# Squares and the fp16 high half of q and k moved from GpSimd to ScalarE, and the fp16 copy of the probabilities made by a casting DMA from GpSimd's queue

## The chip, the core and the metric

The kernel runs on one core of one Trainium2 chip. The metric is device time in microseconds (us) of that core: 1417.48 us before the change, the median of three runs. Five engines matter: TensorE (PE, with its weight loads shown as PEld), VectorE (DVE), ScalarE (ACT), GpSimd (POOL), and SyncE (SP), which issues the DMAs.

## What is computed

One transformer block over 8 batches of 512 tokens of width 128, with 16 heads of width 64 and a mixture of experts:

```
mod  = silu(c) @ wmod                      # shift, scale and gate, twice
h    = layernorm(x) * (1 + ca) + sa;  h = rmsnorm(h) * norm_w
q, k, v = h @ Wq, h @ Wkv
q, k = head_rmsnorm(q), head_rmsnorm(k)    # x / norm(x) per head, times (gamma+1)*8
sim  = tanh(q k^T / 50) * 50 / 8
out  = softmax(sim) @ v @ Wo
x    = x + ga * out
h    = layernorm(x) * (1 + cb) + sb
x    = x + gb * (routed experts, 4 of 16, plus 2 shared)(h)
```

## The kernel before

All five engines run the same list of slots, one for each head of each batch: `run` (L365) goes over batches b = -1 to 7 and heads h = 0 to 15, batches 2 to 5 in a hardware loop, and then drains. s = 16 b + h counts heads. Each engine has its own `slot(b, h)`, and in it the work of many stages is written out in a fixed order, each looking ahead or behind by its own number of heads. An engine takes its instructions strictly in that order, and waits on counting semaphores where it needs another engine. So what sets the order of the work around the change is this list written by hand.

The path of one head, with the slot in which each part is done (h is the slot at hand):

- PE projects q and k of head group and token tile "h + 12" into bank M6 (L689), and ACT copies them to `qk` (L508). One such tile holds four heads' q and k for 128 tokens, 128x512.
- The squares of tile "h + 11" go to `sq`. In slots b = -1 and b = 0 up to the 27th tile ACT makes them from PSUM in slot h + 12 (L513). The other 101 are made by POOL (L427). DVE sums them per head (L990, `ss`).
- POOL multiplies k by gamma (L431), and DVE finds inverse roots of the sums by integer arithmetic and Newton steps on small tiles of 4 to 36 columns (`inverse_root`, L909 to 924, called at chosen places between the larger DVE instructions).
- For tile "h + 7" POOL multiplies q and k by those roots (L457), copies the result as fp16 to the high half of `qks` (L462) and subtracts it to get the fp16 low half (L466).
- PE transposes tile "h + 5" (L647) into M6, and ACT copies it to `QK` (L499). SP swaps halves of k by DMA into `KS` (L406, L407).
- PE makes the scores of head s + 1 in two halves (L613, L614). ACT applies tanh (L480) and, in the same or next slot, exp in place in `pr` (L489), 128x1024 at a time. `pr` has two buffers.
- When both halves of head s have their exp, POOL makes `ph`, the fp16 copy of the probabilities, 128x2048 (L438). DVE subtracts to get the low half `pl` (L1019). PE then multiplies `ph` and `pl` with V one slot later (L628 to L630), and DVE divides (L1030, L1032).
- V of tile "h + 8" is projected into M6 (L709), ACT makes its fp16 high half `Vh` (L530), DVE its low half `Vl` (L1001). M6 is free for the next transposes only when `Vl` is done.
- In slots 6 to 14 of each batch the feed-forward part of the batch before runs beside this: PE `gate_up` into bank M7 (L790, L791), ACT tanh (L572), DVE two products for each half (L1047, L1053), PE `spread` (L798), DVE `hj` (L1015), one expert pair a slot. In slots 0 to 5 DVE does layer norms, residuals and the routing (L1203 to L1277).

Order of an ACT slot: tanh of the gate, `QK` copy (L499), second half of exp (L489), `qk` copy (L508), tanh of the scores, first half (L480), `Vh` (L530), tanh, second half (L480), pair output copy (L555, odd slots), first half of exp of the next head. Order of a DVE slot: first gate half, sum of squares (L990), second gate half, `Vl`, `hj`, `pl` (L1019), the division of the head before; the small steps stand between. Order of a POOL slot: squares (L427), key product (L431), `ph` (L438), root product (L457), high half (L462), low half (L466).

Of the kernel before, what the change touches and what calls it, by code (L numbers as in the profile page):

```python
# [29 lines left out]
ALU = mybir.AluOpType  # L30
# [7 lines left out]
HEADS = 16  # L38
# [15 lines left out]
LN_EPS = 1e-5  # L54
RMS_EPS = 1.1920928955078125e-07
NORM_MIN = 1e-12
SQUARES_ACT = HEADS + 11
RING = 2 * GH
UPPER = -4096
ROUTE_SCALE = 2.5  # L60
# [6 lines left out]
def block_kernel(nc, x, wqkv, wo, wg, wu, wd, wr, gq, gk, nw, ebias, cT, wmod, out):  # L67
    ctx = ExitStack()
    with ctx:
# [255 lines left out]
        hQ_rdy = sem("hQ_rdy")  # L325
        h2_split = sem("h2_split")
        sqa_d = sem("sqa_d")
        sq_d = sem("sq_d")
        kg_d = sem("kg_d")
        qn_d = sem("qn_d")  # L330
        qhi_d = sem("qhi_d")
        qlo_rdy = sem("qlo_rdy")
        phi_d = sem("phi_d")


        l_gu, l_cb = sem("l_gu"), sem("l_cb")
# [7 lines left out]
        def live(b, h, ahead=0):  # L344

            return not isinstance(b, int) or 0 <= HEADS * b + h + ahead < LAST

        def act_squares(b):

            return isinstance(b, int) and b < 1  # L350

        def batch(b):
            return not isinstance(b, int) or 0 <= b < NB
# [33 lines left out]
        with nc.Block() as block:  # L387
# [24 lines left out]
            @block.gpsimd  # L412
            def _(pool):
                def slot(b, h):
                    i, s = h % GH, HEADS * b + h
                    if live(b, h, 11):

                        par, g, t = ((h + 11) // GH) % 2, (h + 11) % HEADS // GH, (h + 11) % NT
                        a = s + 11
                        hold(pool, qk_ev, a + 1)  # L420
                        if first(b, 0) and a == 0:
                            pool.wait_ge(gam_rdy, 1)
                        if act_squares(b):
                            pool.wait_ge(sqa_d, a + 1)
                        else:
                            hold(pool, ss_rdy, a)
                            nc.gpsimd.tensor_tensor(sq[:], qk[:, par, t].rearrange("p r n -> p (r n)"),  # L427
                                                    qk[:, par, t].rearrange("p r n -> p (r n)"),
                                                    ALU.mult).then_inc(sq_d, 1)
                            pool.wait_ge(sq_d, a + 1 - SQUARES_ACT)  # L430
                        nc.gpsimd.tensor_tensor(qk[:, par, t, 1], qk[:, par, t, 1], gam[:, GW * g:GW * g + GW],  # L431
                                                ALU.mult).then_inc(kg_d, 1)
                    if live(b, h):

                        hold(pool, exp_d, 2 * s + 2)
                        if not isinstance(b, int) or s >= 2:
                            hold(pool, o_ps, s - 1)
                        nc.gpsimd.tensor_scalar(ph[:, h % 2].rearrange("p a q -> p (a q)"),  # L438
                                                pr[:, h % 2].rearrange("p a q -> p (a q)"),
                                                1.0, 0.0, ALU.mult, ALU.add).then_inc(phi_d, 1)  # L440
                    if h == 3 and batch(b + 1):

                        if live(b, h, 12):
                            hold(pool, qk_ps, HEADS * b + h + 13)
                        pool.wait_ge(hQ_up, b + 2)
                        nc.gpsimd.tensor_tensor(hQ[1][:], aux[:], upQ, ALU.subtract).then_inc(hQ_rdy, 1)
                    if h == 5 and batch(b - 1):

                        pool.wait_ge(h2_up, b)
                        nc.gpsimd.tensor_tensor(h2[1][:], h2T[:], up2, ALU.subtract).then_inc(h2_split, 1)  # L450
                    if live(b, h, 7):

                        par, t, a = ((h + 7) // GH) % 2, (h + 7) % NT, s + 7
                        pool.wait_ge(hn_rdy, (GROUPS * b + (h + 7) // GH) + 1)
                        pool.wait_ge(kg_d, a + 1)
                        v = qk[:, par, t].rearrange("p r (h d) -> p (r h) d", d=DH)
                        nc.gpsimd.tensor_tensor(v, v, hn[:, t * 2 * GH:(t + 1) * 2 * GH].unsqueeze(2)  # L457
                                                .to_broadcast((P, 2 * GH, DH)), ALU.mult).then_inc(qn_d, 1)
                        hold(pool, qn_d, a + 1)
                        if live(b, h, 5):  # L460
                            hold(pool, t_ps, s + 5 + 1)
                        nc.gpsimd.tensor_scalar(qks[:, (h + 7) % 2, :, 0, :],  # L462
                                                qk[:, par, t].rearrange("p r (h d) -> p (r h) d", d=DH),
                                                1.0, 0.0, ALU.mult, ALU.add).then_inc(qhi_d, 1)
                        pool.wait_ge(qhi_d, a + 1)
                        nc.gpsimd.tensor_tensor(qks[:, (h + 7) % 2, :, 1, :],  # L466
                                                qk[:, par, t].rearrange("p r (h d) -> p (r h) d", d=DH),
                                                qks[:, (h + 7) % 2, :, 0, :], ALU.subtract).then_inc(qlo_rdy, 1)
                run(pool, slot)

            @block.scalar
            def _(act):
# [18 lines left out]
                def slot(b, h):  # L491
# [10 lines left out]
                    if live(b, h, 12):  # L502

                        par, a = ((h + 12) // GH) % 2, s + 12
                        act.wait_ge(qk_ps, a + 1)
                        if not isinstance(b, int) or a >= 8:
                            act.wait_ge(qlo_rdy, a - 8 + 1)
                        nc.scalar.activation(qk[:, par, i].rearrange("p r n -> p (r n)"), proj_banks(b)[0][:],  # L508
                                             ACT.Copy).then_inc(qk_ev, 1)
                        if isinstance(b, int) and a < SQUARES_ACT:  # L510
                            if a:
                                act.wait_ge(ss_rdy, a)
                            nc.scalar.activation(sq[:], proj_banks(b)[0][:], ACT.Square).then_inc(sqa_d, 1)  # L513
                    if h == 3 and batch(b + 1):

                        act.wait_ge(hQ_up, b + 2)
# [4 lines left out]
                    if tile:  # L521
                        gate(b, tile, 1)
                    tanh(b, h, 0)
                    if live(b, h, 8):

                        g, a = (h + 8) % HEADS // GH, s + 8
                        act.wait_ge(v_ps, a + 1)
                        if h == 8:
                            act.wait_ge(rV_rdy, b + 2)
                        nc.scalar.activation(Vh[:, i, GH * g:GH * g + GH, 0:DH],  # L530
                                             proj_banks(b)[1][:, 0:GW].rearrange("p (h d) -> p h d", d=DH), ACT.Copy,
                                             scale=rV[:, i:i + 1]).then_inc(v_ev, 1)
                    if tile == 0:
                        gate(b, tile, 1)
                    tanh(b, h, 1)
                    if h == 4 and batch(c):

                        act.wait_ge(x2_ps, b)
                        nc.scalar.activation(h2T[:], M7[:], ACT.Identity, scale=modC[:, 4:5],
                                             bias=modC[:, 3:4]).then_inc(h2_rdy, 1)  # L540
# [44 lines left out]
            def _(pe):  # L585
# [47 lines left out]
                def slot(b, h):  # L633
# [38 lines left out]
                    if live(b, h, 12):  # L672
# [4 lines left out]
                            pe.wait_ge(hQ_rdy, b + 2)  # L677
                        if first(b, 0):
                            if live(b, h, 11):
                                pe.wait_ge(sqa_d, s + 12)  # L680
                        elif live(b, h, 5):
                            pe.wait_ge(t_ev, s + 5 + 1)
                        elif live(b, h, 7):
                            pe.wait_ge(v_evac, s + 8)
                        elif live(b, h, 11):
                            pe.wait_ge(qk_ev, s + 12)
# [8 lines left out]
                    if live(b, h, 8):  # L695
# [6 lines left out]
                                pe.wait_ge(v_evac, s + 8)  # L702
                        elif live(b, h, 12):
                            pe.wait_ge(qk_ev, s + 13)
                            if isinstance(b, int) and s + 12 < SQUARES_ACT:
                                pe.wait_ge(sqa_d, s + 13)
                        elif live(b, h, 5):
                            pe.wait_ge(t_ev, s + 6)
                        mm3(proj_banks(b)[1][:, 0:GW], part(hV, slice(i * P, (i + 1) * P)),  # L709
# [174 lines left out]
            def _(dve):  # L884
# [71 lines left out]
                def slot(b, h):  # L956
# [26 lines left out]
                    if live(b, h, 11):  # L983

                        par, t = ((h + 11) // GH) % 2, (h + 11) % NT
                        if act_squares(b):
                            dve.wait_ge(sqa_d, s + 11 + 1)
                        else:
                            dve.wait_ge(sq_d, s + 11 + 1 - SQUARES_ACT)
                        V.tensor_reduce(ss[:, par, t, :], sq[:].rearrange("p (h d) -> p h d", d=DH),  # L990
                                        AX_X, ALU.add).then_inc(ss_rdy, 1)
                    between(b, h, 1)
# [22 lines left out]
                        V.tensor_tensor(hj[:, tile % 2, :], hb[:], M7[:], ALU.mult).then_inc(hj_rdy, 1)  # L1015
                    if live(b, h):

                        dve.wait_ge(phi_d, s + 1)
                        V.tensor_tensor(pl[:, h % 2], pr[:, h % 2], ph[:, h % 2], ALU.subtract).then_inc(plo_rdy, 1)  # L1019
                    between(b, h, 5)  # L1020
                    if live(b, h, -1):
# [296 lines left out]
```

## Time and profile before

| what | value |
|---|---|
| runs, us | 1418.35, 1417.48, 1409.81 (median 1417.48) |
| span of the profiled execution, first to last instruction | 1408.9 us |
| time of that execution as a whole | not listed; the three runs lie 0.9 to 9.5 us above the span |
| busy DVE / PE / POOL / ACT | 82% / 75% / 70% / 61% of the span |
| granted TensorE clock, mean | 0.910 |
| DMA engines | 22 GB/s over the span, mostly idle |

The span has three parts: a prologue up to 80 us, in which weights are loaded and split; eight batches of heads from 80 to 1348 us, of some 163 us each where the feed-forward part runs beside them; and a tail to 1409 us, in which the last feed-forward part runs alone. "Busy" includes the time in which an instruction has started but is held by something that is not shown as a wait.

### The profile page before, as it was taken

The numbers are of one execution on the slowest core, as the hardware profiler recorded it, in microseconds if no ns is written. First come the engines' busy times: TensorE is split into PE (matmuls) and PEld (weight loads), VectorE is DVE, ScalarE is ACT, GpSimd is POOL, SyncE is SP. The second block draws the span as 40 slices with busy tenths as digits, with TensorE's granted clock in tenths as the row PEclk, the third lists the DMA queues.
The fourth block names the chain that finished last, engine by engine and source line by source line (L and its number), as shares of the span: only waits on it lengthen the run. The fifth ranks groups of instructions, "written<-read, shape, count | busy, mean of one in ns | idle before, by whom it ended". The sixth has DMA issues, their size and how long they took to land. (4 is left out here: it accounts for less than half of the span.)

```text
span 1408.9 us, 29317 instructions
## 1 busy us (share of the span) xinstructions
PE 1053.4 (75%) x10662; PEld 745.3 (53%) x10662; DVE 1156.9 (82%) x2125; ACT 859.5 (61%) x1172; POOL 990.1 (70%) x773
## 2 busy tenths in 40 slices
PE   3567778578786887778786778868877688777867
PEld 2444455466555664556554565546645466455544
DVE  5877789998789878998879987998879888688656
ACT  1477886556765766667656667657655576566621
POOL 2687888758986778778777688867778667775210
PEclk9989999889998999999998999989988899889988
DMA  4010001000010001000010000100010000000000
GB/s 166 5 34 16 16 17 31 16 1 17 16 39 16 17 12 30 16 16 17 17 40 16 2 16 19 39 16 17 3 30 16 16 16 17 19 13 16 16 16 7
DMA packets 19675, 30.43 MB, mean 22 GB/s; under 512 B 2112, under 2 KB 14400, under 8 KB 19392
## 3 DMA queue, kind: packets, MB, share of 16 engines
q1 hardware_dynamic: 19520, 28.40, 7.3%
q8 instruction: 92, 1.51, 0.5%
q14 instruction: 63, 0.52, 0.1%
HBM read 9.52 MB, written 2.10 MB: 8 GB/s over the span
## 5 line engine op out<-in xcount | busy, mean ns | idle before, releaser
L438 POOL TENSOR_SCALAR ph<-pr 128x2048 f16<-128x2048 f32 x128 | 248.2, 1939 | 260.1 <-ACT pr L489 259.8
L1019 DVE TENSOR_TENSOR pl<-pr,ph 128x2048 f16<-128x2048 f32 x128 | 316.7, 2474 | 4.2 <-POOL ph L438 4.2
L489 ACT ACTIVATE pr<-pr 128x1024 f32<-128x1024 f32 x256 | 270.4, 1057 | 0.0
L480 ACT ACTIVATE pr<-S 128x1024 f32<-128x1024 f32 x256 | 261.3, 1024 | 4.5 <-DVE pl L1019 4.5
L628 PE MATMUL O<-Vh,ph 128*128 128x65 f16 x2048 | 224.0, 203 | 3.3 <-DVE O_sb L1032 3.3
L629 PE MATMUL O<-Vl,ph 128*128 128x64 f16 x2048 | 223.0, 201 | 0.0
L630 PE MATMUL O<-Vh,pl 128*128 128x65 f16 x2048 | 222.7, 202 | 0.0
L466 POOL TENSOR_TENSOR qks<-qk,qks 128x512 f16<-128x512 f32 x128 | 210.2, 1642 | 10.7
L613 PE MATMUL S<-QK 128*128 128x512 f16 x512 | 206.9, 404 | 1.7 <-DMA KS<-QK 1.7
L614 PE MATMUL S<-QK,KS 128*128 128x512 f16 x512 | 204.3, 399 | 0.0
L628 PEld LDWEIGHTS O<-Vh,ph 128*128 128x128 f16 x2048 | 199.9, 103 | 7.8 <-DVE pl L1019 4.3
L629 PEld LDWEIGHTS O<-Vl,ph 128*128 128x128 f16 x2048 | 201.3, 104 | 4.8 <-issue 1.4
L499 ACT ACTIVATE QK<-M 128x1024 f16<-128x1024 f16 x128 | 130.9, 1023 | 118.1 <-PE M L647 115.7
L630 PEld LDWEIGHTS O<-Vh,pl 128*128 128x128 f16 x2048 | 200.7, 103 | 0.0
L457 POOL TENSOR_TENSOR qk<-qk,hn 128x512 f32<-128x512 f32 x128 | 140.1, 1095 | 13.8 <-DVE hn L1115 13.3
L462 POOL TENSOR_SCALAR qks<-qk 128x512 f16<-128x512 f32 x128 | 130.3, 1018 | 25.3 <-POOL qk L457 19.4
L427 POOL TENSOR_TENSOR sq<-qk 128x512 f32<-128x512 f32 x101 | 135.9, 1345 | 9.8 <-DVE ss L990 9.8
L572 ACT ACTIVATE xh<-M 128x256 f32<-128x256 f32 x126 | 48.4, 384 | 150.8 <-PE M L592 145.5
L647 PE MATMUL M<-ident,qks 128*128 128x128 f16 x1024 | 83.8, 228 | 65.8 <-DVE Vl L1001 52.4
L990 DVE TENSOR_REDUCE ss<-sq 128x8 f32<-128x512 f32 x128 | 87.0, 680 | 55.0 <-POOL sq L427 52.4
L431 POOL TENSOR_TENSOR qk<-qk,gam 128x256 f32<-128x256 f32 x128 | 110.3, 862 | 22.5 <-ACT sq L513 7.4
L647 PEld LDWEIGHTS M<-ident,qks 128*128 128x128 f16 x1024 | 67.5, 103 | 85.9 <-issue 56.4
(202 smaller groups left out, 2475.4 us busy)
## 6 DMA issues: line engine op xcount, KB each, us to landing
KS<-QK SPq DMA_DIRECT2D x64, 256.0 KB, 3.6
x_in<-in_x SPq DMA_DIRECT2D x8, 256.0 KB, 2.9
x<-in_x SPq DMA_DIRECT2D x8, 256.0 KB, 3.5
out<-hb SPq DMA_DIRECT2D x8, 256.0 KB, 2.6
pr<-in_wqkv SPq DMA_DIRECT2D x1, 1536.0 KB, 7.0
OT<-in_wg SPq DMA_DIRECT2D x1, 576.0 KB, 10.9
OT<-in_wu SPq DMA_DIRECT2D x1, 576.0 KB, 11.8
wd_sb<-in_wd SPq DMA_DIRECT2D x1, 576.0 KB, 12.8
```

What stands on the lines that cost most here:

```text
L438: nc.gpsimd.tensor_scalar(ph[:, h % 2].rearrange("p a q -> p (a q)"), pr[:, h % 2].rearrange("p a q -> p (a q)"), 1.0, 0.0, ALU.mult, ALU. ...
L457: nc.gpsimd.tensor_tensor(v, v, hn[:, t * 2 * GH:(t + 1) * 2 * GH].unsqueeze(2) .to_broadcast((P, 2 * GH, DH)), ALU.mult).then_inc(qn_d, 1)
L466: nc.gpsimd.tensor_tensor(qks[:, (h + 7) % 2, :, 1, :], qk[:, par, t].rearrange("p r (h d) -> p (r h) d", d=DH), qks[:, (h + 7) % 2, :, 0, ...
L480: nc.scalar.activation(pr[:, k, 2 * u:2 * u + 2, :], S[u][:], ACT.Tanh, scale=QSCALE * QSCALE / SOFTCLAMP).then_inc(tanh_d, 1)
L489: nc.scalar.activation(half, half, ACT.Exp, scale=SOFTCLAMP * DH ** -0.5).then_inc(exp_d, 1)
L613: mm(S[u][:, a, :], QK[:, 1, r, ks], QK[:, 0, r, :], start=True, stop=False)
L614: last = mm(S[u][:, a, :], KS[:, r, ks], QK[:, 0, r, :], start=False, stop=True)
L628: mm(o, ph[:, k % 2, t, qs], Vh[:, t, k, :], start=(t == 0), stop=False)
L629: mm(o[:, 0:DH], ph[:, k % 2, t, qs], Vl[:, t, k, :], start=False, stop=False)
L630: last = mm(o, pl[:, k % 2, t, qs], Vh[:, t, k, :], start=False, stop=(t == NT - 1))
L647: last = nc.tensor.transpose(T16[:, n, :], qks[:, (h + 5) % 2, n].rearrange("p a d -> p (a d)"), ident16[:])
L1019: V.tensor_tensor(pl[:, h % 2], pr[:, h % 2], ph[:, h % 2], ALU.subtract).then_inc(plo_rdy, 1)
```

## The change

- The POOL squares go. ACT makes all 128 squares, from `qk` in SBUF, in its slot h for tile h + 12, between the two tanh of the scores; it waits for its own copy and for DVE's sum of the tile before.
- The fp16 high half of q and k goes from POOL to ACT, as a copy after the second tanh, for tile h + 6 (before: tile h + 7, on POOL). It waits for POOL's root product and for the transposes that free the buffer.
- The low half stays on POOL, and moves from tile h + 7 to tile h + 6, so it follows ACT's copy in the same slot. PE still transposes tile h + 5.
- The fp16 copy `ph` is a DMA of 1 MB in, 0.5 MB out from GpSimd's queue, which casts on the way, with a semaphore for each of the two buffers. POOL's place in the order and its waits before the issue are the same. DVE waits for 16 counts for each copy.
- PE's waits in the prologue slots name ACT's copy where they named ACT's squares.

```diff
 # GpSimd, slot(b, h)
-                        hold(pool, qk_ev, a + 1)
                         if first(b, 0) and a == 0:
                             pool.wait_ge(gam_rdy, 1)
-                        if act_squares(b):
-                            pool.wait_ge(sqa_d, a + 1)
-                        else:
-                            hold(pool, ss_rdy, a)
-                            nc.gpsimd.tensor_tensor(sq[:], qk[:, par, t].rearrange("p r n -> p (r n)"),
-                                                    qk[:, par, t].rearrange("p r n -> p (r n)"),
-                                                    ALU.mult).then_inc(sq_d, 1)
-                            pool.wait_ge(sq_d, a + 1 - SQUARES_ACT)
+                        hold(pool, sqa_d, a + 1)
...
-                        nc.gpsimd.tensor_scalar(ph[:, h % 2].rearrange("p a q -> p (a q)"),
-                                                pr[:, h % 2].rearrange("p a q -> p (a q)"),
-                                                1.0, 0.0, ALU.mult, ALU.add).then_inc(phi_d, 1)
+                        pool.dma_start(ph[:, h % 2], pr[:, h % 2]).then_inc(phi_d[h % 2], 16)
...
-                        hold(pool, qn_d, a + 1)
-                        if live(b, h, 5):
-                            hold(pool, t_ps, s + 5 + 1)
-                        nc.gpsimd.tensor_scalar(qks[:, (h + 7) % 2, :, 0, :],
...
-                        nc.gpsimd.tensor_tensor(qks[:, (h + 7) % 2, :, 1, :],
...
+                    if live(b, h, 6):
+                        par, t, a = ((h + 6) // GH) % 2, (h + 6) % NT, s + 6
+                        pool.wait_ge(qhi_d, a + 1)
+                        nc.gpsimd.tensor_tensor(qks[:, (h + 6) % 2, :, 1, :],
+                                                qk[:, par, t].rearrange("p r (h d) -> p (r h) d", d=DH),
+                                                qks[:, (h + 6) % 2, :, 0, :], ALU.subtract).then_inc(qlo_rdy, 1)
 # ScalarE, slot(b, h)
-                        if isinstance(b, int) and a < SQUARES_ACT:
-                            if a:
-                                act.wait_ge(ss_rdy, a)
-                            nc.scalar.activation(sq[:], proj_banks(b)[0][:], ACT.Square).then_inc(sqa_d, 1)
...
                     tanh(b, h, 0)
+                    if live(b, h, 12):
+                        par, a = ((h + 12) // GH) % 2, s + 12
+                        act.wait_ge(qk_ev, a + 1)
+                        if not isinstance(b, int) or a:
+                            act.wait_ge(ss_rdy, a)
+                        nc.scalar.activation(sq[:], qk[:, par, i].rearrange("p r n -> p (r n)"),
+                                             ACT.Square).then_inc(sqa_d, 1)
...
                     tanh(b, h, 1)
+                    if live(b, h, 6):
+                        par, t, a = ((h + 6) // GH) % 2, (h + 6) % NT, s + 6
+                        act.wait_ge(qn_d, a + 1)
+                        if live(b, h, 4):
+                            act.wait_ge(t_ps, a - 1)
+                        nc.scalar.activation(qks[:, (h + 6) % 2, :, 0, :],
+                                             qk[:, par, t].rearrange("p r (h d) -> p (r h) d", d=DH),
+                                             ACT.Copy).then_inc(qhi_d, 1)
 # VectorE, slot(b, h)
-                        if act_squares(b):
-                            dve.wait_ge(sqa_d, s + 11 + 1)
-                        else:
-                            dve.wait_ge(sq_d, s + 11 + 1 - SQUARES_ACT)
+                        dve.wait_ge(sqa_d, s + 11 + 1)
...
-                        dve.wait_ge(phi_d, s + 1)
+                        dve.wait_ge(phi_d[h % 2], 16 * (PAIRS * b + h // 2 + 1))
                         V.tensor_tensor(pl[:, h % 2], pr[:, h % 2], ph[:, h % 2], ALU.subtract).then_inc(plo_rdy, 1)
```

## Rows read from the trace of the kernel before

**Rows 1.** The page, part 1: engine, busy us, share of the span, instructions
```profile
PE 1053.4 (75%) x10662; PEld 745.3 (53%) x10662; DVE 1156.9 (82%) x2125; ACT 859.5 (61%) x1172; POOL 990.1 (70%) x773
```
**Rows 2.** Busy time by stretch in batch 4: slots 3 to 6, then 9 to 11
```profile
core 0: us, PE busy (x) PEld busy (x) DVE busy (x) ACT busy (x) POOL busy (x), PEclk, DMA share, GB/s
...
736.00:784.00 48.00, 33.12 (x322) 23.83 (x321) 46.47 (x94) 26.69 (x36) 36.36 (x29) 0.79 0.05 12
...
804.00:830.00 26.00, 23.82 (x266) 18.03 (x266) 21.68 (x36) 19.11 (x27) 20.04 (x15) 1.00 0.09 22
```
**Rows 3.** Timeline of DVE: `pl` of slots 4, 10 and 11 of batch 4
```profile
759.51 2.29 DVE L1019 TENSOR_TENSOR pl<-pr,ph 128x2048 f16<-128x2048 f32 x1
...
821.34 2.69 DVE L1019 TENSOR_TENSOR pl<-pr,ph 128x2048 f16<-128x2048 f32 x1
...
829.17 2.71 DVE L1019 TENSOR_TENSOR pl<-pr,ph 128x2048 f16<-128x2048 f32 x1
```
**Rows 4.** One DVE line by itself: shortest, median and longest ns
```profile
L920 DVE SCALAR_TENSOR_TENSOR nt_<-ny x126: 161/196/1894, 16.7 to 1365.6; 128x32 f32<-128x32 f32 x54, 128x36 f32<-128x36 f32 x42, 128x4 f32<-128x4 f32 x30
```
**Rows 5.** POOL's six lines, each by itself: shortest, median, longest ns
```profile
L438 POOL TENSOR_SCALAR ph<-pr x128: 1887/1898/3407, 83.0 to 1345.5; 128x2048 f16<-128x2048 f32 x128
...
L427 POOL TENSOR_TENSOR sq<-qk x101: 1029/1039/3161, 214.1 to 1246.0; 128x512 f32<-128x512 f32 x101
...
L462 POOL TENSOR_SCALAR qks<-qk x128: 617/619/2692, 48.1 to 1299.1; 128x512 f16<-128x512 f32 x128
...
L466 POOL TENSOR_TENSOR qks<-qk,qks x128: 1151/1166/3312, 49.2 to 1301.7; 128x512 f16<-128x512 f32 x128
...
L457 POOL TENSOR_TENSOR qk<-qk,hn x128: 1031/1042/3091, 46.9 to 1298.0; 128x512 f32<-128x512 f32 x128
...
L431 POOL TENSOR_TENSOR qk<-qk,gam x128: 716/729/2864, 31.2 to 1249.3; 128x256 f32<-128x256 f32 x128
```
**Rows 6.** Timeline of POOL in slot 10
```profile
818.00 1.90 POOL L438 TENSOR_SCALAR ph<-pr 128x2048 f16<-128x2048 f32 x1 [0.29 <-POOL qk L431]
...
821.98 3.07 POOL L466 TENSOR_TENSOR qks<-qk,qks 128x512 f16<-128x512 f32 x1
```
**Rows 7.** Groups of DVE's lines: busy us, mean ns | idle before
```profile
L1019 DVE TENSOR_TENSOR pl<-pr,ph 128x2048 f16<-128x2048 f32 x128 | 316.7, 2474 | 4.2 <-POOL ph L438 4.2
...
L920 DVE SCALAR_TENSOR_TENSOR nt_<-ny 128x32 f32<-128x32 f32 (+2 forms) x126 | 73.6, 584 | 3.0
...
L922 DVE TENSOR_TENSOR nt_<-nt_,nx 128x32 f32<-128x32 f32 (+2 forms) x126 | 51.0, 405 | 3.7
...
L924 DVE SCALAR_TENSOR_TENSOR ny<-nt_,ny 128x32 f32<-128x32 f32 (+2 forms) x126 | 41.6, 330 | 2.2
...
L916 DVE TENSOR_SCALAR nt_<-nx 128x32 int32<-128x32 int32 (+2 forms) x42 | 33.2, 790 | 1.2
```
**Rows 8.** ACT's squares by themselves: shortest, median, longest ns
```profile
L513 ACT ACTIVATE sq<-M x15: 591/591/597, 83.5 to 200.1; 128x512 f32<-128x512 f32 x15
```
**Rows 9.** Timeline of ACT: exp of slots 4, 10 and 11
```profile
746.76 1.05 ACT L489 ACTIVATE pr<-pr 128x1024 f32<-128x1024 f32 x1
...
816.65 1.06 ACT L489 ACTIVATE pr<-pr 128x1024 f32<-128x1024 f32 x1
...
821.11 1.06 ACT L489 ACTIVATE pr<-pr 128x1024 f32<-128x1024 f32 x1
...
824.01 1.05 ACT L489 ACTIVATE pr<-pr 128x1024 f32<-128x1024 f32 x1
```
**Rows 10.** Timeline of PE: the transposes of slot 11
```profile
822.43 0.62 PE L647 MATMUL M<-ident,qks 128*128 128x128 f16 x8
```
**Rows 11.** DMA: issues by line with KB and us to landing (page, part 6)
```profile
KS<-QK SPq DMA_DIRECT2D x64, 256.0 KB, 3.6
...
pr<-in_wqkv SPq DMA_DIRECT2D x1, 1536.0 KB, 7.0
```
**Rows 12.** Busy time by stretch, columns as in rows 2: first loads
```profile
5.00:10.00 5.00, 1.29 (x6) 1.29 (x7) 1.26 (x4) 0.00 (x0) 2.05 (x3) 1.00 1.03 424
```

More of the change, by code:

```diff
@@ L56 @@
 NORM_MIN = 1e-12
-SQUARES_ACT = HEADS + 11
 RING = 2 * GH
@@ L327, in block_kernel @@
         sqa_d = sem("sqa_d")
-        sq_d = sem("sq_d")
         kg_d = sem("kg_d")
@@ L332, in block_kernel @@
         qlo_rdy = sem("qlo_rdy")
-        phi_d = sem("phi_d")
+        phi_d = [sem(f"phi_d{i}") for i in range(2)]
         l_gu, l_cb = sem("l_gu"), sem("l_cb")
@@ L346, in live @@
             return not isinstance(b, int) or 0 <= HEADS * b + h + ahead < LAST
-        def act_squares(b):
-            return isinstance(b, int) and b < 1
         def batch(b):
@@ L458, in slot @@
                                                 .to_broadcast((P, 2 * GH, DH)), ALU.mult).then_inc(qn_d, 1)
-                        hold(pool, qn_d, a + 1)
-                        if live(b, h, 5):
-                            hold(pool, t_ps, s + 5 + 1)
-                        nc.gpsimd.tensor_scalar(qks[:, (h + 7) % 2, :, 0, :],
+                    if live(b, h, 6):
+                        par, t, a = ((h + 6) // GH) % 2, (h + 6) % NT, s + 6
+                        pool.wait_ge(qhi_d, a + 1)
+                        nc.gpsimd.tensor_tensor(qks[:, (h + 6) % 2, :, 1, :],
                                                 qk[:, par, t].rearrange("p r (h d) -> p (r h) d", d=DH),
-                                                1.0, 0.0, ALU.mult, ALU.add).then_inc(qhi_d, 1)
-                        pool.wait_ge(qhi_d, a + 1)
-                        nc.gpsimd.tensor_tensor(qks[:, (h + 7) % 2, :, 1, :],
-                                                qk[:, par, t].rearrange("p r (h d) -> p (r h) d", d=DH),
-                                                qks[:, (h + 7) % 2, :, 0, :], ALU.subtract).then_inc(qlo_rdy, 1)
+                                                qks[:, (h + 6) % 2, :, 0, :], ALU.subtract).then_inc(qlo_rdy, 1)
                 run(pool, slot)
@@ L679, in slot @@
                             if live(b, h, 11):
-                                pe.wait_ge(sqa_d, s + 12)
+                                pe.wait_ge(qk_ev, s + 12)
                         elif live(b, h, 5):
@@ L704, in slot @@
                             pe.wait_ge(qk_ev, s + 13)
-                            if isinstance(b, int) and s + 12 < SQUARES_ACT:
-                                pe.wait_ge(sqa_d, s + 13)
                         elif live(b, h, 5):
```

## The prediction

> **What bounds the kernel now.** I read the shares of busy time first. DVE leads with 1156.9 us and POOL has 990.1 [rows 1]. A mean over stages says little, so next came the stretches of one steady batch. From 736 to 784 us (slots 3 to 6) DVE is busy for 46.47 of 48 us; from 804 to 830 us (slots 9 to 11) for 21.68 of 26, while PE has 23.82 and ACT 19.11 [rows 2]. So there are two kinds of slot: long ones, in which DVE never rests, and short ones, in which the ring through ACT, PE and DVE sets the pace. From `pl` to `pl` a short slot takes 829.17 - 821.34 = 7.83 us [rows 3]; the timeline shows six of the sixteen between 7.6 and 8.8, and the batch's mean is about 10.2.
>
> The next look was at what DVE's time consists of. L920, a Newton step on at most 36 columns, has a shortest time of 161 ns, a median of 196 and a longest of 1894 [rows 4]. The 1894 is POOL's `ph` copy, whose undisturbed time is 1887 to 1898 [rows 5]. These small steps wait, inside what the profile calls busy, until the POOL instruction under way has ended. It goes both ways: POOL's low half takes 1151 ns at best and 3.07 us where it began behind DVE's `pl` [rows 5, 6]. The two engines hold each other up where both read two SBUF operands or copy within SBUF. This is the first thing that the change acts on. The second is the delay from the end of exp to the landing of `ph`.
>
> **Gain: DVE's holds.** Undisturbed, the 420 steps of L920, L922, L924 and L916 would take 0.19 us each, 79.8 us together; they take 73.6 + 51.0 + 41.6 + 33.2 = 199.4 [rows 4, 7]. That is 119.6 us of waiting. `pl` at its undisturbed 2.29 us [rows 3] would take 293.1, and takes 316.7 [rows 7]: 23.6 more. Together 143 us. Routing and norm lines that I don't list behave alike; I estimate some 200 us for all.
>
> Which part leaves with the three POOL instructions? A POOL instruction of length d is hit with a chance that grows with d and holds for d/2 on average, so each weighs as d squared: 1.89, 1.03 and 0.62 us give 5.0; the low half and the root product stay, 1.15 and 1.03 us, 2.4, and so does the key product, 0.72, 0.5 [rows 5]. So 5.0 of 7.9, or 0.6 of 200, goes: 120 us. Holds in the short slots are paid from DVE's idle time, so I count two thirds, where DVE is full: **80 us gained**, 10 a batch. Bounds: nothing, if writing the DMA's descriptors holds DVE just as long, and 120.
>
> **The two ACT instructions.** A square takes 0.59 us [rows 8]; the copy with equal columns should match it, so 1.2 us a slot. 101 squares and 128 copies add 229 x 0.59 = 135 us of ACT work. In the long slots ACT's idle time hides it (26.69 busy of 48 [rows 2]). In the short ones a new chain matters, since the low half now follows ACT's copy in the same slot and PE's next transposes stand behind it. Slot 10: exp ends at 816.65 + 1.06 = 817.71, ACT's next exp starts at 821.11 [rows 9], so its ordinary work takes 3.4. With the square, 4.0, and with the copy, 4.6. The low half adds 1.15 [rows 5] and some 0.2 of signals: 5.95. Transposes 0.62 [rows 10] and 0.3 of signals: 6.9. `QK` copy and exp, about 1.0 and 1.05 [rows 9]: 8.9 us from exp to exp, where now it is 825.06 - 817.71 = 7.35 [rows 9]. Behind the copy on ACT stand the pair copy and the next exp, which the same ring contains. Six slots of 7.6 to 8.8 go to 8.9, some 3.8 us a batch, over seven batches: **27 us lost**. Below: nothing, if they borrow from the long slots before them; above: 1.2 in each of 128 slots, 150.
>
> The square also waits for DVE's sum of the tile before, with `Vh` and the second tanh behind it. In the long slots DVE comes late to that sum, but its own `Vl` comes later still, so I cost it at nothing; if that cover goes, `Vh` is late and so is M6 for the transposes. In return DVE no longer waits for POOL's squares: a wait that only changes place, zero.
>
> **The casting DMA.** Now `ph` takes 1.90 us after exp, plus up to 0.3 [rows 5, 6]. The nearest DMA rows: 256 KB in 3.6 us, 1536 KB in 7.0 [rows 11]; when full, the engines move 424 GB/s [rows 12]. For 1 MB read, the small one plus 768 KB at 424 GB/s gives 3.6 + 1.85 = 5.5; a line between the two rows gives 5.7. Neither casts nor comes from POOL. I add 0.3 for POOL to begin and 0.5 for descriptors that POOL writes itself, and take **6.5 us**. Low end: the written 0.5 MB sets the time, 3.6 + 0.6 = 4.2. High end: casting at half the rate, 6.5 + 2.5 = 9, rounded to 10 for descriptors.
>
> What covers it: in slot 4 exp ends at 747.81 and `pl` starts at 759.51, 11.7 us later; in slot 10 it is 821.34 - 817.71 = 3.6 [rows 3, 9]. Long slots hide 6.5 altogether. In short slots DVE waits up to 2.9, once on entering a run of them, for afterwards exp is just as early in each and the 8.9 us ring is longer. The late `pl` also holds up tanh two heads on, through a ring of two slots: from `pl` through division, gate halves and `hj` to the next exp about 11.2, plus 6.5, is 17.7 or 8.85 a slot, level with the other ring. The entries cost me 1.3 a batch: **10 us lost**. If the cover is gone altogether each us of latency costs half a us in every short slot and all of it at each entry. POOL holds nothing behind the issue but its root product.
>
> **Sum.** -80 + 27 + 10 = -43 us. The profiled span is 1408.9; span and surroundings go to 1366 and some. The runs' median stands 8.6 above the span, so against it: 1417.5 - 43 = **1374 us**, 3% less.
>
> The Trainium skill, "SBUF — State Buffer", section "SBUF: two separate sides", speaks against the change: POOL can't write descriptors while DVE runs in a two-port mode, so such a DMA starts when the DVE instruction ends. Here the DVE instructions that could do this would be the small copies and scalar steps, and none near the issue in a short slot; by the page the sum keeps its sign.
>
> **Rivals.**
> 1. *The DMA is slow* (slower). At 10 us the two-slot ring is 21.2, 10.6 a slot: six short slots lose 2.4 each over now, 14, and two entries 6 each, 12; less 10 gained, +16 a batch. At 9 it is about +9. Over seven to eight batches +65 to +120: **1480**. It decides from about 8 us on. For: no row shows a cast or a DMA from POOL. Against: DMA engines are idle, and the full rate is high.
> 2. *The low half meets `pl`* (slower). If `ph` lands at about 4.5 us, `pl` starts just before the low half, which then waits for its 2.3, as in [rows 6]. From exp: 4.5 + 2.3 + 1.15 + 0.2, transposes 0.9, ACT 2.05, makes 11.1 us a short slot, +3 over now, 18 a batch; 130 less 80 is +50: **1467**. For: the same collision is in the trace. Against: it needs a landing within 5 us of exp. The Trainium skill, "DMA: Bandwidth & Descriptors", section "Anatomy of one DMA — SWDGE (gpsimd) path", gives 2.0 us plus bytes at 436 GB/s, 4.4 us for 1 MB as its estimate; by that rule this rival would be right. No row here shows it.
> 3. *No relief* (no change). Descriptor writing holds DVE as the copy did, so 0.7 of the gain is missing: -24 + 37 = +13, less what short slots borrow: **1420**. For: it is the same engine and memory. Against: the work is far smaller than 2048 columns in 128 partitions.
>
> **Chances.** Forecast 0.50, with its own range 1340 to 1400; slow DMA 0.18; collision 0.12; no relief or an even balance 0.20. Changes of under 1% (14 us) are about what the measurement can't tell from none. Most of the forecast and a little of the third case is faster by over 1%: 0.52; within 1%: 0.18; slower: 0.30. The range of 8 in 10 is 1335 to 1475; its low end is a gain of 120 with the ring borrowing from the long slots, its high end lies within both slower rivals.
>
> **What would show it.** DVE's small steps should fall toward 0.2 us, L920's mean below 350 ns with a longest near 1.2; `pl` near 2.3; DVE's busy time down by 100 or more; ACT up by some 135 and POOL at about 470 to 500. Exp to the start of `pl` in slot 10 should be 6 to 7 us, long slots 2 us shorter, short slots near 9. I am wrong on the DMA if `pl` shows waits of more than 3 us for it in long slots too; on the ring if transposes don't wait for the low half; on the gain if the small steps keep lengths of 1 us and more.

## The result and the profile after

The changed kernel takes 1454.25 us, median of four runs (1449.96 to 1459.87), against 1415.33 us for the kernel before in the same session (median of four): 2.8% slower, ratio 1.0284 with a 95% interval of 1.0249 to 1.0319. The forecast was 1374 us, 3% faster. The time lies within the stated range, but the direction was wrong.

The page's first part of the changed kernel, to hold against [rows 1]:

```profile
span 1453.0 us, 29135 instructions
...
PE 1071.7 (74%) x10662; PEld 738.0 (51%) x10662; DVE 1029.3 (71%) x2125; ACT 973.5 (67%) x1401; POOL 656.5 (45%) x544
```

DVE lost 127.6 us of busy time (1156.9 - 1029.3), ACT gained 114, and yet the span is 44 us longer. No engine is as full as DVE was. The groups of the page tell what is being waited for. Behind the first bar stand busy time and the mean of one instruction in ns, behind the second the idle time of the engine ahead of the group and what ended it:

```profile
L447 POOL TENSOR_TENSOR qks<-qk,qks 128x512 f16<-128x512 f32 x128 | 230.1, 1798 | 358.5 <-ACT qks L527 358.5
L1008 DVE TENSOR_TENSOR pl<-pr,ph 128x2048 f16<-128x2048 f32 x128 | 323.1, 2524 | 91.9 <-DMA ph<-pr 91.4
...
L641 PE MATMUL M<-ident,qks 128*128 128x128 f16 x1024 | 89.6, 238 | 233.9 <-POOL qks L447 222.1
...
L417 POOL TENSOR_TENSOR qk<-qk,gam 128x256 f32<-128x256 f32 x128 | 193.4, 1511 | 12.7 <-DVE gam L967 7.1
```

L447 is the low half (L466 before), L1008 is `pl` (L1019 before), L641 the transposes (L647 before), L417 the key product (L431 before). The line to see is L641: PE's matmuls stood still for 222.1 us until POOL had written the low half. The same two groups in the kernel before:

```profile
L466 POOL TENSOR_TENSOR qks<-qk,qks 128x512 f16<-128x512 f32 x128 | 210.2, 1642 | 10.7
...
L647 PE MATMUL M<-ident,qks 128*128 128x128 f16 x1024 | 83.8, 228 | 65.8 <-DVE Vl L1001 52.4
```

The low half was far above its undisturbed 1.15 us there too: by POOL's timelines 33 of the 128 took over 1.3 us, and in the changed kernel 48 do, which adds up to some 82 us beyond the undisturbed time. New is above all that PE waits for it. The waits say how often, and what stands beside it (total us, times, longest us):

```profile
POOL qks L447 <- ACT qks L527: 358.5, 127, 8.0
...
PE M L641 <- POOL qks L447: 222.1, 98, 7.1
...
DVE pl L1008 <- DMA ph<-pr: 91.4, 77, 4.2
```

PE has that wait 98 times in 128 slots, so also in slots in which the low half wasn't held. Two waits look as if they could be the cause, 222 us for the low half and 91 us for the DMA; the profile alone doesn't decide between them.

The relief of DVE that was forecast did come. Groups of DVE's small steps, to hold against [rows 7]:

```profile
L912 DVE SCALAR_TENSOR_TENSOR nt_<-ny 128x32 f32<-128x32 f32 (+2 forms) x126 | 45.1, 358 | 3.0
...
L914 DVE TENSOR_TENSOR nt_<-nt_,nx 128x32 f32<-128x32 f32 (+2 forms) x126 | 30.4, 241 | 3.7
```

L912 is L920 before: 73.6 us have become 45.1. L914 is L922: 51.0 have become 30.4.

Where do the 44 us lie? The ends of the last exp of each batch on ACT's timelines cut the spans into these stretches (us; run 3, which opens the ring, is told of below):

| stretch | before | changed | run 3 |
|---|---|---|---|
| to the first head's exp | 82.9 | 89.6 | 83.7 |
| batch 0 (no feed-forward part beside it) | 122.7 | 140.5 | 114.4 |
| batch 1 | 163.7 | 172.1 | 150.5 |
| batches 2 to 5, all four | 658.1 | 663.4 | 626.4 |
| batches 6 and 7 | 317.9 | 319.1 | 298.2 |
| behind the last exp | 63.5 | 68.3 | 68.2 |

More than half of the loss, 24.5 us, comes before batch 1 begins. In batches 2 to 5 gain and loss nearly cancel: 5 us in four batches.

A ring is a chain of waits that comes back to where it began: here exp on ACT, then ACT's high half, POOL's low half, PE's transposes, ACT's `QK` copy and ACT's next exp. What it looks like where it goes badly, slot 9 of batch 4. Timelines of ACT, POOL, DVE and PE:

```profile
836.36 1.05 ACT L470 ACTIVATE pr<-pr 128x1024 f32<-128x1024 f32 x1
...
842.42 0.65 ACT L527 ACTIVATE qks<-qk 128x512 f16<-128x512 f32 x1
...
849.56 1.06 ACT L470 ACTIVATE pr<-pr 128x1024 f32<-128x1024 f32 x1
...
858.68 1.05 ACT L470 ACTIVATE pr<-pr 128x1024 f32<-128x1024 f32 x1
```
```profile
838.09 0.59 POOL L424 DMA_DIRECT2D ph<-pr  x1 [0.62 <-ACT pr L470]
...
843.14 2.82 POOL L447 TENSOR_TENSOR qks<-qk,qks 128x512 f16<-128x512 f32 x1 [2.27 <-ACT qks L527]
```
```profile
842.67 2.28 DVE L1008 TENSOR_TENSOR pl<-pr,ph 128x2048 f16<-128x2048 f32 x1
```
```profile
846.02 0.92 PE L641 MATMUL M<-ident,qks 128*128 128x128 f16 x8 [2.50 <-POOL qks L447]
```

Exp ends at 837.41. `pl` starts 5.3 us later, at 842.67; the `ph` copy had landed at 842.24, and DVE still had `hj` to finish. ACT's high half ends at 843.07, and the low half starts at 843.14, half a microsecond after `pl`. It should take 1.16 us and takes 2.82, ending at 845.96, about 1.0 after `pl` ends at 844.95. The transposes follow, then `QK` and exp, which ends at 850.62: 13.2 us from exp to exp. This is the second rival of the prediction, down to its order of events. Where the low half gets in ahead of `pl`, as in the next slot, the same ring takes 859.73 - 850.62 = 9.1 us. The low half took 1.66 us longer than in that slot, the ring 4.1: from the low half's end to exp's end it is 4.66 us here and 2.68 there, and part of that is TensorE's clock (last section). Over batches 1 to 7 the timelines give the same picture: 12.3 us from exp to exp in the mean where the low half is held, 9.3 where it isn't.

### The profile page after: what moved, and what is told of

Same layout as the page of the kernel before. It is cut to its first block and busy times, and to the rows that moved or that the text cites. A ratio compares the mean times of both kernels' runs of the same rounds, so it can differ in the third digit from the quotient of the medians.

```text
span 1453.0 us, 29135 instructions
## 1 busy us (share of the span) xinstructions
PE 1071.7 (74%) x10662; PEld 738.0 (51%) x10662; DVE 1029.3 (71%) x2125; ACT 973.5 (67%) x1401; POOL 656.5 (45%) x544
## 5 line engine op out<-in xcount | busy, mean ns | idle before, releaser
L447 POOL TENSOR_TENSOR qks<-qk,qks 128x512 f16<-128x512 f32 x128 | 230.1, 1798 | 358.5 <-ACT qks L527 358.5
L1008 DVE TENSOR_TENSOR pl<-pr,ph 128x2048 f16<-128x2048 f32 x128 | 323.1, 2524 | 91.9 <-DMA ph<-pr 91.4
L641 PE MATMUL M<-ident,qks 128*128 128x128 f16 x1024 | 89.6, 238 | 233.9 <-POOL qks L447 222.1
L607 PE MATMUL S<-QK 128*128 128x512 f16 x512 | 225.8, 441 | 0.0
L424 POOL DMA_DIRECT2D ph<-pr x128 | 75.7, 591 | 327.8 <-ACT pr L470 315.3
L622 PE MATMUL O<-Vh,ph 128*128 128x65 f16 x2048 | 201.7, 195 | 5.6 <-DVE O_sb L1021 5.6
L641 PEld LDWEIGHTS M<-ident,qks 128*128 128x128 f16 x1024 | 66.6, 106 | 268.5 <-POOL qks L447 219.4
L623 PE MATMUL O<-Vl,ph 128*128 128x64 f16 x2048 | 201.3, 193 | 0.0
L624 PE MATMUL O<-Vh,pl 128*128 128x65 f16 x2048 | 201.1, 194 | 0.0
L417 POOL TENSOR_TENSOR qk<-qk,gam 128x256 f32<-128x256 f32 x128 | 193.4, 1511 | 12.7 <-DVE gam L967 7.1
L441 POOL TENSOR_TENSOR qk<-qk,hn 128x512 f32<-128x512 f32 x128 | 136.7, 1068 | 14.4 <-DVE hn L1104 12.0
L1036 DVE SCALAR_TENSOR_TENSOR xh<-xh,M 128x256 f32<-128x256 f32 x126 | 52.6, 418 | 124.7 <-ACT xh L566 123.6
L990 DVE SCALAR_TENSOR_TENSOR Vl<-M,rV,Vh 128x256 f16<-128x256 f32 x120 | 57.8, 482 | 106.9 <-ACT Vh L515 106.1
L489 ACT ACTIVATE qk<-M 128x512 f32<-128x512 f32 x116 | 69.3, 598 | 84.3 <-PE M L586 81.6
```

Source lines behind the costliest of these rows:

```text
L447: nc.gpsimd.tensor_tensor(qks[:, (h + 6) % 2, :, 1, :], qk[:, par, t].rearrange("p r (h d) -> p (r h) d", d=DH), qks[:, (h + 6) % 2, :, 0, ...
L607: mm(S[u][:, a, :], QK[:, 1, r, ks], QK[:, 0, r, :], start=True, stop=False)
L622: mm(o, ph[:, k % 2, t, qs], Vh[:, t, k, :], start=(t == 0), stop=False)
L623: mm(o[:, 0:DH], ph[:, k % 2, t, qs], Vl[:, t, k, :], start=False, stop=False)
L624: last = mm(o, pl[:, k % 2, t, qs], Vh[:, t, k, :], start=False, stop=(t == NT - 1))
L641: last = nc.tensor.transpose(T16[:, n, :], qks[:, (h + 5) % 2, n].rearrange("p a d -> p (a d)"), ident16[:])
```

## The experiments

Three theories were put to the chip. *Ring*: the low half now stands between ACT's copy and PE's transposes in one and the same slot, so each slot pays the ring, and more when `pl` holds the low half. *DMA*: the landing of `ph` is too late. *ACT*: 229 more instructions on ACT are too many. Each run stands beside runs of the kernel before on the same chip (1410.7 to 1413.6 us); all values are medians. Differences between runs of different sessions can be off by a few us, which their ratios to the kernel before put right.

**1. The DMA alone**, in the kernel before.

```diff
-                        nc.gpsimd.tensor_scalar(ph[:, h % 2]..., pr[:, h % 2]..., 1.0, 0.0, ALU.mult, ALU.add).then_inc(phi_d, 1)
+                        pool.dma_start(ph[:, h % 2], pr[:, h % 2]).then_inc(phi_d[h % 2], 16)
...
-                        dve.wait_ge(phi_d, s + 1)
+                        dve.wait_ge(phi_d[h % 2], 16 * (PAIRS * b + h // 2 + 1))
```

> The kernel before with only the casting DMA in place of POOL's copy of the probabilities; squares, high half and low half stay as they were. Ring theory (the change costs because the low half now stands between ACT's copy and PE's next transposes, and is held by pl): that ring isn't there, POOL holds DVE for some 90 us less, the landing at exp + 5 us costs short slots some 1 us; 1375 to 1415. DMA theory (the latency of the copy is what costs): 1440 or more, with pl waiting for the DMA for over 90 us.

Measured: 1366.65 against 1413.63, ratio 0.9665 (0.9637 to 0.9693). The DMA by itself gives 47 us, and the time lies 8 us below what was expected. Its groups:

```profile
L1017 DVE TENSOR_TENSOR pl<-pr,ph 128x2048 f16<-128x2048 f32 x128 | 310.1, 2423 | 94.1 <-DMA ph<-pr 94.1
...
L464 POOL TENSOR_TENSOR qks<-qk,qks 128x512 f16<-128x512 f32 x128 | 152.5, 1191 | 10.7
```

`pl` waits for the landing for 94.1 us here, as long as in the changed kernel (91.4), in a kernel that is faster than before. So that wait isn't what makes the change slow. The DMA theory, which expected 1440 or more, falls.

**2. Only the two moves to ACT**: the changed kernel with POOL's copy of the probabilities back, the reverse of the edit above.

> The changed kernel with the probabilities copied by POOL again as before; squares and high half stay on ACT, the low half at its new place. Ring theory: the ring is there and pl starts earlier after exp, so the low half is held by pl more often than 48 times; 1440 to 1500. DMA theory: the cost goes with the DMA, and the lighter POOL gains; 1380 to 1415. ACT theory (135 us more work on ACT is what costs): about 1450.

Measured: 1533.63 against 1413.63, ratio 1.0839 (1.0813 to 1.0864): 120 us slower than before, outside even what the ring theory had allowed, and far from the 1380 to 1415 of the DMA theory and the 1450 of the ACT theory. The low half by itself (shortest, median, longest ns):

```profile
L449 POOL TENSOR_TENSOR qks<-qk,qks x128: 1153/2324/3284, 52.5 to 1432.5; 128x512 f16<-128x512 f32 x128
```

With `ph` made in 1.9 us, `pl` starts earlier after exp and the low half is held in more than half of the slots: 92 take over 1.3 us, where the changed kernel has 48. The later landing of the DMA had kept `pl` out of the low half's way in the others.

**3. The ring opened**: the changed kernel with high and low half one tile further ahead.

```diff
 # ScalarE and GpSimd
-                    if live(b, h, 6):
+                    if live(b, h, 7):
...
-                        par, t, a = ((h + 6) // GH) % 2, (h + 6) % NT, s + 6
+                        par, t, a = ((h + 7) // GH) % 2, (h + 7) % NT, s + 7
...
 # ScalarE
-                        if live(b, h, 4):
+                        if live(b, h, 5):
                             act.wait_ge(t_ps, a - 1)
 # both: qks[:, (h + 6) % 2 ...] becomes qks[:, (h + 7) % 2 ...]
```

> The changed kernel with ACT's high half and POOL's low half one tile further ahead (h + 7 in place of h + 6, as the low half was before the change), so that a whole slot lies between the low half and the transposes that need it. Nothing else is changed. Ring theory: PE's 222 us of waiting for the low half fall below 40, and the time to 1350 to 1400, below both kernels. DMA theory and ACT theory: 1435 to 1455, since latency and work are the same.

Measured: 1338.56, ratio 0.9455 (0.943 to 0.9481), 75 us below before and 116 below the changed kernel, with the same instructions and the same DMA. It went further than expected. ACT's busy time is 975.0 us, as in the changed kernel: the ACT theory falls too. Its low half's group, then the view of that line by itself, who waited for it:

```profile
L447 POOL TENSOR_TENSOR qks<-qk,qks 128x512 f16<-128x512 f32 x128 | 228.1, 1782 | 369.3 <-ACT qks L527 362.2
```
```profile
  PE M L641: 13.8, 6
```

The low half is held by `pl` as much as before (mean 1782 ns against 1798), and PE waited for it six times, where the same view of the changed kernel has 101. In this kernel a held low half costs only where somebody is due behind it.

**4. The ring opened, without the DMA**: the kernel of the third run with POOL's copy.

> The kernel of the third run (high and low half one tile further ahead) with POOL's own copy of the probabilities in place of the casting DMA. Ring theory: the two ACT instructions alone cost little once the ring is open, and save POOL's squares and high half; DVE is still held by the copy of 1.9 us; 1380 to 1410, some 50 us above the third run, which would be the DMA's own worth. If the DMA is worth nothing once the ring is open: 1335 to 1350.

Measured: 1351.57 against 1412.25, ratio 0.9561 (0.9527 to 0.9595). That is well below the 1380 expected and close to the other case, a DMA worth nothing: it is worth 13 us here (a difference of ratios of 1.1%, taken over two sessions), where it is worth 47 in the kernel before and 79 in the closed ring (run 2 against the changed kernel). What a part is worth depends on what else is late.

**5. The low half that reads nothing**: the changed kernel, where POOL writes zeros in place of the low half of q and k, so that this part of the computation is left out.

```diff
-                        pool.wait_ge(qhi_d, a + 1)
-                        nc.gpsimd.tensor_tensor(qks[:, (h + 6) % 2, :, 1, :], qk..., qks..., ALU.subtract).then_inc(qlo_rdy, 1)
+                        hold(pool, qhi_d, a + 1)
+                        pool.memset(qks[:, (h + 6) % 2, :, 1, :], 0.0).then_inc(qlo_rdy, 1)
```

> The changed kernel with the low half of q and k left out: POOL writes zeros in its place, an instruction that reads no SBUF, at the same point and behind the same wait. Ring theory: it is no longer held by pl (82 us in 48 slots) and is 0.6 us shorter, so the ring is some 0.6 us shorter in nearly each slot; 1340 to 1390. If only the holds by pl matter and not the ring: 1370 to 1400. DMA theory and ACT theory: 1440 to 1455.

Measured: 1313.36 against 1413.63, ratio 0.9278 (0.9254 to 0.9302), below every expectation.

**6. The low half that reads one operand**: as run 5, but with `tensor_scalar(..., 0.0, 0.0, mult, add)` in place of `memset`; the low half is left out here too.

> The changed kernel with the low half left out in another way: POOL writes zeros by a scalar operation that reads one SBUF operand, at the same point and behind the same wait; undisturbed it takes 0.62 us, near the 0.53 of the run with the plain zeros (1313). It tells the hold from the length. If the hold by pl is what costs: it is held as before, now and then for 2.3 us, and the time lies near 1370 to 1400. If only the length of the ring costs: 1315 to 1330.

Measured: 1393.48 against 1412.25, ratio 0.9854 (0.9817 to 0.989), within what was expected of a hold. The two instructions by themselves, the plain zeros first:

```profile
L447 POOL MEMSET qks<- x128: 519/525/1073, 52.4 to 1207.1; 128x512 f16 x128
```
```profile
L447 POOL TENSOR_SCALAR qks<-qk x128: 614/616/2790, 52.5 to 1288.3; 128x512 f16<-128x512 f32 x128
```

Undisturbed they differ by 0.09 us, 12 us over 128 slots. The one that only writes never goes beyond 1.07 us; the one that reads one SBUF operand goes up to 2.79. By the timelines 42 of each begin while a `pl` is under way: the plain zeros take 0.525 us in the mean even there, the others 2.30. The kernels differ by 80 us. So it is the hold by `pl`, and not the length of the instruction, that makes most of the difference. One reservation: a POOL instruction that reads also holds DVE, whose busy time is 1003.4 us here against 984.9 in run 5; how much of the 80 us is that side was not separated.

**7. The order forced**: the changed kernel with one wait more.

```diff
+                        if live(b, h, 6):
+                            dve.wait_ge(qlo_rdy, s + 6 + 1)
                         dve.wait_ge(phi_d[h % 2], 16 * (PAIRS * b + h // 2 + 1))
                         V.tensor_tensor(pl[:, h % 2], pr[:, h % 2], ph[:, h % 2], ALU.subtract)
```

> The changed kernel with one wait more and nothing less: DVE starts pl only when POOL's low half of the same slot is done, so the low half can never be held by pl, while the ring keeps its whole length. Hold theory: pl is later by up to 1.3 us, the low half never takes over 1.2, and the time falls by about the 82 us of holds seen in the changed kernel less what the later pl costs; 1375 to 1410. If the holds only stand for time that would be waited anyway: 1450 or more, since a wait is added.

Measured: 1411.26 against 1410.71, ratio 1.0004 (0.9989 to 1.002); one microsecond above the interval that the hold theory expected, and far from the 1450 of a wait that only adds. DVE now waits 147.6 us for the low half and 188.9 ahead of `pl` in all, twice as much as in the changed kernel, and the kernel is 43 us faster (40 by the ratios):

```profile
L1010 DVE TENSOR_TENSOR pl<-pr,ph 128x2048 f16<-128x2048 f32 x128 | 337.7, 2639 | 188.9 <-POOL qks L447 147.6
L447 POOL TENSOR_TENSOR qks<-qk,qks 128x512 f16<-128x512 f32 x128 | 149.1, 1165 | 381.7 <-ACT qks L527 381.6
...
L417 POOL TENSOR_TENSOR qk<-qk,gam 128x256 f32<-128x256 f32 x128 | 94.5, 738 | 12.6 <-DVE gam L967 7.1
```

The low half's mean is 1165 ns, so hardly a hold is left, and the time is that of the kernel before. The key product behind it is free as well now, 738 ns against 1511. Of the 116 us between the changed kernel and the open ring the holds thus cost some 40 at least, since the later `pl` has a price too. PE still waits 151.9 us for the low half: that is the ring's own length. Forcing the order is a mend; opening the ring is a cure.

**8. Squares on ACT, high and low half back on POOL** at tile h + 7, the probabilities by DMA. The POOL part is that of the kernel before from `hold(pool, qn_d, a + 1)` on, and ACT's high half is taken out.

> The changed kernel with the high half back on POOL and the low half at its old place (tile h + 7); squares stay on ACT, the probabilities stay a DMA. Ring theory: the ring is open as in the run with the DMA alone (1367), and POOL has 128 us less to do; 1340 to 1370. ACT theory (its added work costs by itself): above 1367 by half of the 64 us added, 1390 or more.

Measured: 1331.05 against 1412.25, ratio 0.9417 (0.9382 to 0.9453), lower than expected and 36 us below the DMA alone. ACT has 101 squares of 0.63 us more than before, 64 us, and the kernel is faster all the same. Run 3 has the high half on ACT besides, with the ring open, and its ratio of 0.9455 overlaps this one: moving the high half gains nothing that can be told from noise, even where it is harmless.

**9 and 10. The DMA cut in halves**, each issued when its half of exp is done: in the kernel of run 3, and in that of run 8.

```diff
+                        for u in range(2):
+                            hold(pool, exp_d, 2 * s + 1 + u)
+                            pool.dma_start(ph[:, h % 2, 2 * u:2 * u + 2],
+                                           pr[:, h % 2, 2 * u:2 * u + 2]).then_inc(phi_d[h % 2], 16)
```

> The kernel of the third run with the casting DMA cut in two halves, each issued when its half of the exp is done. Another 128 issues of 0.6 us on POOL. If the wait of pl for the landing (102 us in the third run) lies on the path: the second half lands some 1 us earlier and the time falls by 10 to 30 us, to 1310 to 1330. If it lies beside other work, or POOL's issues cost as much: 1335 to 1350.

> The kernel with squares on ACT and the rest on POOL (1331) with the casting DMA cut in two halves, as in the sixth kernel, where that took 10 us off. If pl's wait for the landing (86 us) lies partly on the path: 1310 to 1325. If POOL, which has more to do here, is late with the second issue: 1325 to 1340.

(The sixth kernel of this expectation is run 9 here.)

Measured: 1328.76 against 1412.25, ratio 0.9421 (0.9369 to 0.9472), where the whole DMA had 0.9455 (the intervals overlap, so the gain is not clear there), and 1308.72 against 1410.71, ratio 0.9297 (0.9262 to 0.9331), clearly below run 8. In the last, which came out 1 us below its expectation, `pl` waits 44.7 us for the DMA where run 8 has 86.1. Each half lands 2.9 us after its issue:

```profile
L1004 DVE TENSOR_TENSOR pl<-pr,ph 128x2048 f16<-128x2048 f32 x128 | 304.3, 2378 | 44.8 <-DMA ph<-pr 44.7
...
ph<-pr POOLq DMA_DIRECT2D x256, 256.0 KB, 2.9
```

This kernel computes all that the reference asks for and beats both given kernels: 7.0% below before, 10% below the changed one.

## Why the prediction was wrong

**What bounds the kernel: right.** Short and long slots, and DVE's busy time padded by POOL, were read rightly. Run 1 bears it out: with the DMA alone DVE's busy time falls from 1156.9 to 1059.6 us, and the kernel by 47, although `ph` comes later.

**The gain of DVE: right in kind and size, but not cashed.** 120 us of busy time were to go, and 127.6 went. Even the split by squared lengths holds: by it 86 were the copy's and 34 the squares' and the high half's; run 1 (the copy alone) loses 97, run 4 (the other two, ring open) 27. Two thirds of it were to show in the time. Where the low half isn't in the way, half to two thirds do, all costs included: 47 of 97 us in run 1, 75 of 131 in run 3, 81 of 121 in run 8. In the changed kernel PE waits for the low half 98 times, and DVE's saved time turned into idle time (107 us before `Vl` where it was 58, 125 before the first gate product where it was 52).

**The step that failed: the two ACT instructions, 27 us lost.** The term should have been some 116 us, the difference to run 3. The ring was found, and mis-sized in three ways.

- Its length. It was put at 8.9 us with an undisturbed low half of 1.15 us, although [rows 6] showed one of 3.07 held by `pl`. In the changed kernel the mean is 1.80, and the ring takes 9.1 us free and 13.2 held in the two slots shown. The holds are some 40 us or more of the 116 (run 7).
- The slots that pay. It was charged to six slots of a batch, on the ground that long slots have idle time to hide it. But with DVE's work cut, long slots were no longer long: from `pl` to `pl` the timeline's 14.4 us for slot 4 became 11.6, and the ring is just as long in them. In batches 2 to 5 the ring costs 9 us a batch against run 3, where 3.8 had been counted.
- The batches that pay. The sum takes seven batches, those with the feed-forward part beside them. Batch 0, with some 8.2 us a slot before, was counted at nothing, and no reason was given. There the ring costs 26 us, and in batch 1 22.

**The casting DMA: right in kind, mis-sized, and the error was dear.** From the end of exp to the landing it was put at 6.5 us. In the median it is 5.05: 0.7 until POOL issues, 4.4 from issue to landing; the shortest is 4.35. The page's DMA issues of the changed kernel:

```profile
ph<-pr POOLq DMA_DIRECT2D x128, 512.0 KB, 4.4
```

At 6.5 us the low half would mostly have been through, by an estimate: ACT's high half ends 4.8 us after exp in the median, and the low half takes 1.16. At 5.05 the two arrive together. No run tried a later landing with all else the same; the nearest is run 7, where `pl` waits for the low half and the kernel is 43 us faster. The Trainium skill, "DMA: Bandwidth & Descriptors", section "Anatomy of one DMA — SWDGE (gpsimd) path", gives a fit from which 4.4 us for 1 MB follow, an estimate; this trace agrees to the tenth, if the bytes read are counted. The prediction cited it as the condition under which the second rival would be right, and gave that rival 0.12.

**The rivals.** The second, the low half meeting `pl`, is the collision that happened: 1467 was its price, 1454 the measured time. It was said to need a landing within 5 us of exp; the median is 5.05, and in slot 9 it was 4.83. That its price came so close is partly luck. It charged the collision to every short slot of seven batches; 48 low halves of 128 were held, for some 40 us or more of the time, and up to 73 us (run 7 less run 3) are the ring without a hold, batch 0 among them, which this rival hadn't counted either. The first, a slow DMA, is refuted: the landing is fast, and its waits are as long in the faster kernel of run 1. The third, no relief, is refuted by DVE's 127.6 us.

**What was to be seen in the profile.** L920's mean below 350 ns: 358. ACT up by 135: 114, though each of the two takes 0.63 to 0.64 us and not 0.59; neighbouring instructions on the timeline overlap by 0.1 us or more. Exp to `pl` 6 to 7 us: 5.3 and 5.9 in slots 9 and 10. POOL at 470 to 500: 656.5, because its low half and key product are held longer than before, 1798 and 1511 ns in the mean where they were 1642 and 862. The key product is held the more of the two, and nobody waits for it: in run 5 its mean is 1613 ns, and that kernel is the fastest with the ring closed. The transposes wait for the low half, as was forecast if the ring was read rightly.

**The square's wait for DVE's sum** was costed at nothing. It is 26.5 us in 15 slots in the changed kernel and 73.1 us in 29 in run 8; no run took it away, so its worth is open.

## What to carry to other kernels

When a step moves to another engine and back in the same slot, write out the ring that it closes and count the slots that would be shorter than the ring, in every stage of the program, and as they are after the gain and not before it. Where engines hold each other up, as POOL and DVE do here, the price of a step on the path is its held time, not its shortest. And if such a step must stay, give it one more stage of lead: here that was worth 116 us, for two buffers that were there already.

## What the runs showed of the hardware

- A POOL instruction that reads SBUF waits for DVE's two-operand `pl` already under way, with one operand read (up to 2.79 us for 0.62, run 6) as with two (up to 3.3 for 1.15, changed kernel). One that only writes doesn't (0.525 us in the mean of the 42 that began inside a `pl`, run 5). The Trainium skill, "SBUF — State Buffer", section "Who interferes with whom", states that a DVE instruction with two SBUF inputs contends with a POOL instruction that reads SBUF and not with one that only writes; runs 5 and 6 agree.
- A casting DMA of 1 MB in and 0.5 MB out, SBUF to SBUF, issued by POOL, lands 4.1 to 6.5 us after its issue in the changed kernel, median 4.4. A half of it lands in 2.9 (run 10). A copy of the same size without a cast was not run, so what casting costs is open.
- In slot 9 the stall of PE costs twice. Stretches around slot 9 of the changed kernel, columns as in [rows 2]; the figure behind POOL's is the granted clock:

```profile
842.90:846.00 3.10, 0.62 (x4) 0.38 (x4) 2.57 (x3) 1.71 (x3) 2.85 (x2) 1.00 0.00 0
846.00:849.50 3.50, 3.48 (x18) 2.56 (x19) 0.68 (x2) 1.13 (x2) 0.65 (x1) 0.52 0.00 0
849.50:853.00 3.50, 3.50 (x19) 2.44 (x17) 1.15 (x3) 2.52 (x5) 1.65 (x2) 0.99 0.62 152
```

PE was busy for 0.62 of 3.10 us while it waited for the low half, and in the next 3.5 us the granted clock was 0.52, the lower of the two levels (1.2 GHz), before it came back. The eight transposes right behind the wait took 0.92 us, where those of the slot before took 0.62, and a gate product 0.41 where it was 0.28.
